# Four-stage attention and expert kernel: constants of the third stage loaded in the second, and the order of GpSimd's set-up work in the fourth

### What does this kernel compute?

```python
x = x + retention(layernorm(x), ctx, Wq, Wk, Wv)            # stage 1 (A)
x = x + moe8(layernorm(x), Wg, W1, W2)                      # stage 2 (B): 8 experts, best 2 of them, softmax weights
# stage 3 (C), added to x as well
y = layernorm(x)
y = LN(y + softmax(causal(y @ y.T)) @ y, g1, beta1)         # self attention
y = LN(y + softmax(y @ ctx.T) @ ctx, g2, beta2)             # cross attention
y = LN(y + relu(y @ w1 + b1) @ w2 + b2, g3, beta3)
x = x + y
# stage 4 (D and E), of the new x
x = x + attn16(conv3(layernorm(layernorm(x))), rope) @ proj # 16 heads of 8 channels
x = x + moe4(layernorm(x), router_w, expert_wv, expert_proj) # 4 experts, best 1, gated
return x
```

### What was edited?

- The third stage's constants are allocated ahead of the second stage, loaded on SyncE's queue at the start of the eight-expert router's block, and their masks are cast there by ScalarE. The block that did this at the third stage's start is gone; the load of ScalarE's function table moves to the head of the main block.
- In the fourth stage GpSimd makes the router's small tables ahead of clearing the key and value buffers.
- The table of fill rows (an iota and a memset) moves from the main block to the block of statistics, on GpSimd.

```diff
-def statistics(m, k, phase):
+def statistics(m, k, phase, moe=None):
     nc = m.nc
-    if phase == "C":
-        loaded = m.sem("stats_C_loaded")
-        with nc.Block() as block:
-            @block.sync
-            def _(sp):
-                    for t, src in k.loads:
-                        sp.dma_start(t, src).then_inc(loaded, 16)
-            @block.scalar
-            def _(act):
-                nc.scalar.preload_act_table_set("natural_log_exp_and_others")
-                act.wait_ge(loaded, 16 * len(k.loads))
-                prepare(nc, k, phase)
-        return
...
+        if moe is not None:
+            @block.gpsimd
+            def _(pool):
+                nc.gpsimd.iota(moe.fill_rows[:, :, :, moe.W - 1], [[GT, moe.E + moe.spare], [P, GR]], base=TOK,
+                               channel_multiplier=1, allow_small_or_imprecise_dtypes=True)
+                nc.gpsimd.memset(moe.fill_rows[:, :, :, 0:moe.W - 1], 0.0)
...
# phase_c, ScalarE
+            nc.scalar.preload_act_table_set("natural_log_exp_and_others")
...
# Router
-        self.TABLES = 7
+        self.TABLES = 6
...
-        iota(moe.fill_rows[:, :, :, moe.W - 1], [[GT, moe.E + moe.spare], [P, GR]], TOK, 1)
         pool.wait_ge(self.zeroed, 1)
...
-        nc.gpsimd.memset(moe.fill_rows[:, :, :, 0:moe.W - 1], 0.0).then_inc(made, 1)
         self.plan_tables(pool)
-        pool.wait_ge(made, self.TABLES + 1)
+        pool.wait_ge(made, self.TABLES)
...
# phase_d, SyncE
-            sp.wait_ge(router.made, router.TABLES + 1)
+            sp.wait_ge(router.made, router.TABLES)
             router.fill_spare(sp)
...
# phase_d, GpSimd
+            router.make_tables(pool)
             nc.gpsimd.memset(keys[:], 0.0).then_inc(blank, 1)
             nc.gpsimd.memset(vals[:], 0.0).then_inc(blank, 1)
             pool.wait_ge(blank, 2)
...
             pool.wait_ge(blank, 4)
...
-            router.make_tables(pool)
...
# sort_rows (the eight-expert router), SyncE
+                for t, src in k.third_loads:
+                    sp.dma_start(t, src).then_inc(third_loaded, 16)
             sp.wait_ge(weighed, 1)
...
# sort_rows, ScalarE
+            act.wait_ge(third_loaded, 16 * len(k.third_loads))
+            prepare(nc, k, "C")
             act.wait_ge(parted, 1)
             nc.scalar.activation(apart[:, 1, :], apart[:, 0, :], ACT.Exp).then_inc(powered, 1)
...
# build
+        lent = ctx.enter_context(ExitStack())
         for phase in phases:
+            if phase == "B":
+                constants(Machine(nc, lent), k, dram, "C")
+                k.third_loads = k.loads
...
+            if phase == "C":
+                lent.close()
```

More of the change, by code:

```diff
@@ L184, in constants @@
         k.beta_col = {i: load(f"beta_col{i}", [P, 1], dram[f"L1_xattn_beta{i}"].unsqueeze(1)) for i in (1, 2)}
-        k.masks = load("masks_c", [P, 2, GT], dram["masks"][:, 0:2, :])
-        k.masks_bf = m.sb("masks_c_bf", [P, 2, GT], BF16)
+        k.masks_c = load("masks_c", [P, 2, GT], dram["masks"][:, 0:2, :])
+        k.masks_c_bf = m.sb("masks_c_bf", [P, 2, GT], BF16)
     if phase == "D":
@@ L215, in prepare @@
             nc.scalar.copy(dst[:, :, 1, :], src[:, :, 0, :])
-    if phase in "CD":
+    if phase == "C":
+        nc.scalar.copy(k.masks_c_bf[:, :, :], k.masks_c[:, :, :])
+    if phase == "D":
         nc.scalar.copy(k.masks_bf[:, :, :], k.masks[:, :, :])
@@ L248, in _ @@
                 nc.vector.bn_stats(k.stats[:, r, :], k.x[:, r, :])
-def statistics(m, k, phase):
+def statistics(m, k, phase, moe=None):
     nc = m.nc
-    if phase == "C":
-        loaded = m.sem("stats_C_loaded")
-        with nc.Block() as block:
-            @block.sync
-            def _(sp):
-                with nc.allow_non_contiguous_dma(reason="columns of small vectors"):
-                    for t, src in k.loads:
-                        sp.dma_start(t, src).then_inc(loaded, 16)
-            @block.scalar
-            def _(act):
-                nc.scalar.preload_act_table_set("natural_log_exp_and_others")
-                act.wait_ge(loaded, 16 * len(k.loads))
-                prepare(nc, k, phase)
-        return
     twice = phase == "D"
@@ L720, in phase_c @@
     bank_up = bank_h, bank_sa
-    own = Attention(m, k, "c_self", k.masks_bf[:, 0, :], bank_sa, bank_pt, bank_o)
-    cross = Attention(m, k, "c_cross", k.masks_bf[:, 1, :], bank_sc, bank_pt, bank_o)
+    own = Attention(m, k, "c_self", k.masks_c_bf[:, 0, :], bank_sa, bank_pt, bank_o)
+    cross = Attention(m, k, "c_cross", k.masks_c_bf[:, 1, :], bank_sc, bank_pt, bank_o)
     norms = Norms(m, k)
@@ L1898, in sort_rows @@
     bank_t, bank_s, bank_r, bank_c, bank_l = k.bank[0:2], k.bank[2], k.bank[3], k.bank[4], k.bank[5]
-    zeroed, made = m.sem("sort_zeroed"), m.sem("sort_made")
+    zeroed, made, third_loaded = m.sem("sort_zeroed"), m.sem("sort_made"), m.sem("sort_third_loaded")
     normed, weighed, stored = m.sem("sort_normed"), m.sem("sort_weighed"), m.sem("sort_stored")
@@ L1929, in _ @@
         def _(sp):
+            with nc.allow_non_contiguous_dma(reason="columns of small vectors"):
+                for t, src in k.third_loads:
+                    sp.dma_start(t, src).then_inc(third_loaded, 16)
             sp.wait_ge(weighed, 1)
@@ L2409, in phase_de @@
         k.loads = k.loads + router_loads
-        statistics(mine, k, "D")
         moe.base, moe.end = (mine.sb(f"part_{n}{moe.E}", [P, moe.E]) for n in ("base", "end"))
         moe.fill_rows = mine.sb(f"fill_rows{moe.E}", [P, moe.E + moe.spare, GR, moe.W])
+        statistics(mine, k, "D", moe)
         phase_d(mine, k, dram, moe)
@@ L2427 @@
 PHASES = {"A": phase_with_statistics("A", phase_a), "B": phase_with_statistics("B", phase_b),
-          "C": phase_with_statistics("C", phase_c), "D": phase_de}
+          "C": phase_c, "D": phase_de}
 def build(nc, dram, out, phases="ABCD"):
```

### What did one profiled run look like?

The page is one execution under the profiler, slowest core; times in us unless marked ns, Lnnn a source line. Parts: engine busy times, 40 slices in busy tenths (PEclk is TensorE's granted clock), DMA queues, the critical chain, the costliest instruction groups (busy, mean ns, idle before and its releaser), DMA issues. The chain is left out here.

```text
span 1569.7 us, 31676 instructions
## 1 busy us (share of the span) xinstructions
PE 1189.4 (76%) x9516; PEld 921.8 (59%) x9516; DVE 1015.5 (65%) x2903; ACT 768.9 (49%) x1716; POOL 622.9 (40%) x621
## 2 busy tenths in 40 slices
PE   2997734777761489999982499988999985299995
PEld 2886723666651367676661255656555554188885
DVE  5677395445431578998884278888888875266562
ACT  3662155334331477767752256666656654144441
POOL 2774002777752764343001312334343434134444
PEclk9997567999996589999996699999999996599998
DMA  5110071666683221111000111111111111655550
GB/s 144 41 40 1 0 109 38 151 149 157 156 116 83 51 63 41 41 40 46 14 1 16 47 15 14 23 28 34 26 31 28 32 25 42 180 153 163 166 156 27
DMA packets 134881, 105.56 MB, mean 67 GB/s; under 512 B 31379, under 2 KB 124182, under 8 KB 134806
## 3 DMA queue, kind: packets, MB, share of 16 engines
q1 hardware_dynamic: 120214, 72.45, 18.7%
q0 software_dynamic: 14592, 32.20, 9.1%
HBM read 68.83 MB, written 31.57 MB: 64 GB/s over the span
## 5 line engine op out<-in xcount | busy, mean ns | idle before, releaser
L2376 POOL DMA_INDIRECT tile_rows<-rows_b,tile_b_token x156 | 151.0, 968 | 159.6 <-POOLq L112 112.3
L1075 POOL DMA_INDIRECT c_got<-results_b,c_index x128 | 122.5, 957 | 111.2 <-DVE c_norm_stats L576 69.6
L2214 PEld LDWEIGHTS bank<-tile_down,tile_hidden 128*128 128x128 f32 x1232 | 160.9, 196 | 8.4
L2214 PE MATMUL bank<-tile_down,tile_hidden 128*128 128x128 f32 x1232 | 165.8, 279 | 0.0
L1635 ACT ACTIVATE d_prob<-d_prob 128x512 f32<-128x512 f32 x128 | 80.1, 626 | 153.8 <-DVE d_prob L1353 153.6
L2366 POOL DMA_INDIRECT out_dram<-tile_y,tile_index x76 | 80.9, 1065 | 135.4 <-DVE tile_y L2332 118.0
L1504 PEld LDWEIGHTS bank<-ident,d_prob 128*128 128x128 f32 x512 | 55.2, 144 | 107.6 <-ACT d_prob L1635 64.6
L2200 PE MATMUL bank<-tile_x_rest,tile_w_high 128*128 128x512 f32 x230 | 106.4, 462 | 5.5 <-ACT tile_w_high L2239 3.2
L1504 PE MATMUL bank<-ident,d_prob 128*128 128x128 f32 x512 | 84.8, 289 | 26.6 <-ACT d_probT L1642 26.0
L2186 PE MATMUL bank<-ident,tile_rows 128*128 128x128 f32 x232 | 39.6, 297 | 85.6 <-DMA tile_rows<-rows_b,tile_b_token 58.0
L2342 DVE TENSOR_TENSOR tile_hidden<-tile_silu,bank 128x512 f32<-128x512 f32 x76 | 52.2, 687 | 74.8 <-ACT tile_silu L2264 74.8
(11 more groups left out here) (336 smaller groups left out, 3232.6 us busy)
## 6 DMA issues: line engine op xcount, KB each, us to landing
results_b<-tile_y SPq DMA_DIRECT2D x39, 256.0 KB, 3.1
tile_rows<-rows_e SPq DMA_DIRECT2D x19, 514.0 KB, 4.1
tile_up<-L_ffn_expert_wv_dram SPq DMA_DIRECT2D x19, 512.0 KB
tile_up<-L_ffn_W_dram SPq DMA_DIRECT2D x39, 128.0 KB, 2.1
tile_down<-L_ffn_W_dram SPq DMA_DIRECT2D x39, 128.0 KB, 2.4
tile_down<-L_ffn_expert_proj_dram SPq DMA_DIRECT2D x19, 256.0 KB, 2.7
rows_b<-sort_row SPq DMA_DIRECT2D x16, 260.0 KB
x_rows<-x_dram SPq DMA_DIRECT2D x8, 512.0 KB, 7.2
```

The costliest lines, as they stand in the source:

```text
L1075: pool.indirect_dma_start(tiles(got[:, b, i, :], r), None, dram["results_b"][:, :], bass.IndirectOffsetOnAxis(ap=index[b][:, i, r:r + 1], ...
L2214: last = nc.tensor.matmul(tiles(bank_y[b], r), tiles(hidden[:, b, j, :], r), down_w[:, q, j, :], start=j == 0 and r == 0, stop=j == NK - 1 ...
L2376: pool.indirect_dma_start(rows[:, t % 4, r, :], None, moe.dram_rows[:, :], bass.IndirectOffsetOnAxis(ap=moe.token[:, h:h + 1], axis=0)).th ...
```

### How fast was the old version?

| what | before |
|---|---|
| median of 3 runs (lowest to highest) | 1574.05 us (1568.55 to 1578.84) |
| the profiled execution's own time | 1571.47 us |
| its span in the trace | 1569.7 us |
| mean granted TensorE clock | 0.895 of full |
| busy: TensorE / VectorE / ScalarE / GpSimd | 1189.4 / 1015.5 / 768.9 / 622.9 us |
| stage 3's first load issued, stage 4's first load issued | at 481.65 us, at 847.39 us |

### Did it help?

New time over old: 0.9895, so faster.

| | kernel before | changed kernel | ratio, 95% interval |
|---|---|---|---|
| first measurement, 4 runs each | 1576.16 us (1568.55 to 1578.84) | 1558.61 us (1548.09 to 1564.67) | 0.9895 [0.9863, 0.9927] |
| later, 11 and 6 runs | 1572.42 us (1570.48 to 1578.91) | 1554.23 us (1550.97 to 1560.43) | 0.9874 [0.985, 0.9899] |
| profiled execution: time, span, mean granted clock | 1571.47 us, 1569.7 us, 0.895 | 1558.3 us, 1556.6 us, 0.882 | |

The kernel became faster by about 1%. 1552 us had been forecast.

The account below looks back on a forecast made before the run. The prediction took set-up work at two stage starts, with nothing to overlap it, as what the change shortens: 13.4 + 9.9 = 23.3 us, less about 1 us, so 1574 - 22 = 1552 us, range 1544 to 1559 us.

Parts of the forecast that it names:

- the two starts: Third and fourth stage starts, where only set-up work runs with nothing to overlap it: 13.4 + 9.9 = 23.3 us gained.
- The third stage's start: Block loading constants and casting masks goes; the first index copy moves from 495.13 to about 481.8 us: 13.4 us gained.
- The cast in the router: Eight-expert router: the 1.04 us cast fits ScalarE's 11.53 us of idle time before its exponential, so costs nothing.
- VectorE's start in the fourth stage: Fourth stage's start: with tables made first, VectorE begins near 857.0 us instead of 866.92 us: 9.9 us gained.
- The fill table in the statistics: Fourth stage's statistics, which don't use GpSimd, take the 6.08 us fill; a late start might give back 1 us.
- The clears of the key and value buffers: Fourth stage: clears end near 867 us, first key sum would come at 868 us, so they just fit.
- The sum: Whole kernel: 13.4 + 9.9 = 23.3 us gained, less about 1 us; 1574 - 22 = 1552 us.
- the rest of the program merely shifts: Behind the two starts: what is shortened there shifts the rest of the program.
- The way to the other side: TensorE's granted clock falls about 3% once idle stretches are short, costing 28 us over some 930 us: 1580 us.

### Why was the prediction right about the two starts, and where its sum was off?

The main cause of the faster kernel is that two starts of stages, in which every engine waited for set-up work, became shorter. With the third stage's constants loaded in the second stage, and nothing else changed, the kernel took 1560.5 us beside 1573.24 us (0.9922); with the fourth stage's reordering alone 1568.75 us (0.9965). Their savings add up to 1.13%; both together took 0.9895 of the time in the first measurement and 0.9874 in the second, whose intervals hold that sum.

The step of the prediction that failed is the price of the table of fill rows. It was to be made on GpSimd during the fourth stage's statistics, for perhaps 1 us, since the statistics don't use GpSimd. It cost 2.6 to 3.4 us, because its memset held up VectorE in that block.

- The third stage's start, forecast as 13.4 us: 13.3 us in the trace, from 13.48 us between the barrier and the first index copy to 0.19 us, and 12.3 us in the time of that part alone. The cast in the router took 1.05 us of ScalarE's 11.53 us of idle time, and the exponential behind it started at 196.37 us instead of 196.34 us.
- VectorE's start in the fourth stage, forecast as 9.9 us earlier because the small tables no longer wait for the clears: 10.10 us, from 11.14 to 1.04 us behind GpSimd's first instruction.
- The fill table in the statistics, forecast as possibly 1 us given back by a late start: this term was mis-sized, and its reason was wrong. GpSimd did not start late: its 6.07 us memset began 0.18 us behind the stage's first load. It held up VectorE's TENSOR_SCALAR, 5.58 us instead of 0.19 us, and the block of statistics grew from 8.39 to 11.03 us. With the memset moved behind the first query sum the operation took 0.20 us and the block 7.64 us, so the price is 2.6 us against the kernel before and 3.4 us against the same kernel without it. It is less than the 5.39 us of the hold, since in the kernel before ScalarE waited at the block's end for a constant, 2.79 us, while VectorE was done. That the statistics don't use GpSimd was true and not enough: whether engines disturb each other is also a matter of which operations meet.
- The clears of the key and value buffers were to be over just when VectorE and GpSimd need them: they were not quite. They end at about 861.6 us, and VectorE's first rotation waited 3.70 us for GpSimd to get past them; that took 0.34 us from the 10.10 us.
- The sum, forecast as 23.3 us less 1 us: 13.3 + 7.1 = 20.4 us by the traces, and 17.6 and 18.2 us by the medians of the two measurements. The fill table, 1.6 us dearer than forecast, and the 0.34 us of the clears make up the first 2 us of the miss. The other 2 to 3 us stay open. Both intervals of the ratio hold 20.4 us, so scatter can be all of it; but outside the two starts the three traced executions with both parts of the change (one of them with the fill table made later) took 1311.6 to 1313.1 us, the two of the unedited kernel 1304.8 and 1308.2 us. That the rest of the program merely shifts, as the prediction had it, is therefore not shown to within a few microseconds.
- The way to the other side, a clock lower by 3% behind shorter idle stretches, did not come: 24 runs of the unedited kernel had mean granted clocks of 0.872 to 0.889, ten runs of the changed one 0.876 to 0.893. The first trace of the kernel before, at 0.895, was above all of those 24, and its execution was 3.5 us shorter than that of the second trace, at 0.881. That is about half of the 7.3 us by which the first pair of traces, with 13.1 us between their spans, fell short of the two starts.

### What carries over to other kernels?

Set-up work at a stage's start, where nothing else ran, was worth nearly its full length here (13.3 us in the trace, 12.3 us in the time), and a small table that others wait for belongs ahead of a long clear that nobody needs yet. Before moving a long GpSimd memset to where "GpSimd is idle", look at what VectorE does in that time: one TENSOR_SCALAR in a chain of dependent operations was held until the memset ended, and what that cost depended on how much of it fell into a wait of another engine. When two single traces disagree with the sum of the steps, take a second trace of each kernel before explaining stretches that the change doesn't touch.

### What did the runs show of the hardware?

- A TENSOR_SCALAR of VectorE (128x64, f32, in SBUF) took 5.58 us beside a 6.07 us memset of GpSimd in all three traces in which they met at that place, and 0.19 or 0.20 us without it; TENSOR_TENSOR operations on 64 columns, reading SBUF, took 0.26 to 0.27 us beside the same memset, as they did without it in the kernel before.
- TensorE's clock in one stretch of the same code differs between executions. Behind the last key sum, two stretches of the changed kernel's first trace, the first just ahead of that sum, the second 30 us behind it:

```profile
1230.80:1240.80 10.00, 8.79 (x103) 6.10 (x103) 8.53 (x16) 6.41 (x14) 5.80 (x5) 1.00 0.15 53
1270.80:1280.80 10.00, 10.00 (x89) 6.68 (x91) 5.62 (x23) 5.33 (x12) 0.00 (x0) 0.50 0.01 2
```

  In the second TensorE was busy for all of the 10 us, at 0.50, the lower of its levels (1.2 of 2.4 GHz). In the first trace of the kernel before, TensorE was granted 1.00 in the same 10 us behind the sum and was busy for 8.61 us. The stretch of some 103 us came to 107.3 us there, and to 102.6 us in the second execution that was traced.
